# A feed-forward stage on eight cores: weights of the first quarter in borrowed buffers, statistics row tile by row tile

## The chip, the cores and the metric

The kernel runs on the 8 cores of one Trainium2 chip. Each core works on its own 4 of the 32 batch entries; nothing passes between cores. The metric is the device time in microseconds of the slowest core.

## The reference

```python
x = x + 0.5 * ffn(layernorm(x), w_gate, w_up, w_down)
x = x + attn(layernorm(x), ...)          # a long convolution and three 1024x1024 layers
x = x + 0.5 * ffn(layernorm(x), w_gate, w_up, w_down)

def ffn(x, w_gate, w_up, w_down):        # x (32, 2048, 1024), inner width 4096
    gate = silu(bitlinear(x, w_gate))
    up = bitlinear(x, w_up)
    return bitlinear(gate * up, w_down)
# bitlinear(x, w): each row of x scaled to 127 by its largest magnitude and rounded,
# w rounded to -1, 0, 1 times its mean magnitude, then x @ w.T
```

## The kernel before

The work runs in five parts: the weights are quantized and transposed to DRAM, then comes the first feed-forward (FFN) pass, the convolution, the gated layers of the attention part and the second FFN pass. Both FFN passes are `ffn_phase`; the first also writes a normalized copy for the attention part (`emit_ln`). Only `ffn_phase` changes.

A core has 8192 rows of 1024. `ffn_phase` takes them in 16 mega tiles of 512 rows (m), each of 4 row tiles of 128 rows (r). Instructions are listed by hand: `s.do` and `s.dma` append to the list of one engine, and each engine runs its list in order and waits for the semaphores named. So an instruction that waits holds up all that stands behind it on its engine. `s.dma("sync", ...)` goes through SP's queue, `"scalar"` through ScalarE's (all transposes), `"gpsimd"` through POOL's. Each queue has 8 semaphores in turn, so a DMA also waits for the one eight before it.

One mega tile goes as follows.

- `buildA_load` (line 483) loads x into one of two halves of f_x.
- `buildA_red` (491): VectorE takes sum, maximum and minimum of each row, ScalarE the sum of squares with `accum_out`. `buildA_stats` (505): scale and offset of the layernorm with the quantization, for all four row tiles at once in 128x4 operations, with one Sqrt on ScalarE. `buildA_q` (537): ScalarE applies them (543), VectorE rounds in two steps (544, 545) into f_u, a single buffer of one row tile, and ScalarE issues the transpose of f_u into f_q1T. The next row tile's write to f_u waits for that transpose to have landed (`u_free`).
- `buildB` (555): gate and up product, by quarters of the inner width (oq 0 to 3). A quarter needs 2 MB of wgT and 2 MB of wuT. f_wb holds four slots of 2 MB: even quarters use slots 0 and 1, odd ones 2 and 3. For each row tile 32 matmuls (579, 580) fill two PSUM tiles, ScalarE takes Silu (583), VectorE multiplies into f_pr (585). There are four PSUM tiles of 128x1024, so two row tiles are in flight.
- `rounds` (595), after the last quarter: the largest magnitude of a row of f_pr (599), then for four blocks ScalarE and VectorE round (610, 611), and four transposes bring the row tile into four of the sixteen tiles f_qT0 to f_qT15.
- `buildC` (640): down projection, 64 matmuls for each row tile (658), against the 8 MB of wdT that take all four slots (loaded in two halves, `twd1` once quarter 2 is done, `twd2` once quarter 3 is). VectorE adds the residual (662, the "residual add" below), which frees the PSUM tile, and POOL's queue stores the row tile.

Work for the next mega tile is hung behind the residual adds of this one (`post_r`): behind add 0 the reductions of row tiles 0 and 1, behind add 1 those of 2 and 3, behind add 2 `buildA_stats` and the quantization of row tiles 0 and 1, behind add 3 that of 2 and 3. Quarter 0's loads for the next mega tile wait until row tile 3 of the down projection has left slots 0 and 1, quarter 1's until the down projection ends.

```python
hooks = {0: [lambda m=m: buildA_red(m + 1, 0), lambda m=m: buildA_red(m + 1, 1)],
         1: [lambda m=m: buildA_red(m + 1, 2), lambda m=m: buildA_red(m + 1, 3)],
         2: [lambda m=m: buildA_stats(m + 1), lambda m=m: buildA_q(m + 1, 0), lambda m=m: buildA_q(m + 1, 1)],
         3: [lambda m=m: buildA_q(m + 1, 2), lambda m=m: buildA_q(m + 1, 3)]}
```

## Time and profile before

| what | us |
|---|---|
| median of 2 runs (12378.32 to 12408.21) | 12393.27 |
| the profiled execution | 12383.54 |
| its span, slowest core (core 3) | 12382.0 |
| spans of the 8 cores | 12256.0 to 12382.0 |
| PE busy | 6941.3 (56%) |
| VectorE busy | 3958.0 (32%) |
| ScalarE busy | 2254.8 (18%) |

The profile is of one execution, and its rows are those of core 3. The first FFN pass runs from about 880 to 5030 us of the span, the second from about 8300 to the end. PE is TensorE's matmul stream, DVE VectorE, ACT ScalarE, ACTq and SPq their DMA issues. Mean granted clock of TensorE: 0.802 on this core.

### The profile page before, as it was taken

To read this page: it belongs to the slowest core of one execution; us is meant where nothing else is said; L and a number is where in the kernel's file an instruction comes from. 1 tells how busy PE (TensorE), PEld (TensorE's weight loads), DVE (VectorE), ACT (ScalarE), POOL (GpSimd) and SP (SyncE) were. 2 spreads that over 40 slices of the span, in tenths; PEclk is the share of its full clock that TensorE was granted. 3 is DMA by queue.
4 is the path that set the end of the run, shared out by engine and by line. 5 is a ranking of instruction groups with operands and counts; after the bars stand their busy time and mean duration, and the time that the engine had idled before them with its cause. 6 is when DMAs were issued, how large, how long until landed. Compare 5 with 4: busy or idle time off the path is not lost. (4 is left out here: it accounts for less than half of the span.)

```text
span 12382.0 us, 89316 instructions; the slowest of 8 cores (12256.0 to 12382.0 us)
## 1 busy us (share of the span) xinstructions
PE 6941.3 (56%) x30210; PEld 3064.1 (25%) x30210; DVE 3958.0 (32%) x6746; ACT 2254.8 (18%) x2221; POOL 439.5 (4%) x646
## 2 busy tenths in 40 slices
PE   0006666676676766333344444447667766667667
PEld 0003323232232322221211111113223332323223
DVE  2413333333343333445341111222233223332233
ACT  2102222232222322000001111111122111211121
POOL 0000000000000000121200000000000000000000
PEclk9998888888888888655567777768888888888888
DMA  5644444545545444322322222234445444454444
GB/s 154 180 116 127 151 132 128 151 140 143 135 134 142 140 143 129 88 75 81 77 87 60 85 68 62 62 93 133 139 133 143 146 133 124 136 148 133 139 133 119
DMA packets 1143384, 1498.83 MB, mean 121 GB/s; under 512 B 1026520, under 2 KB 1026521, under 8 KB 1091996
## 3 DMA queue, kind: packets, MB, share of 16 engines
q1 hardware_dynamic: 72236, 1009.10, 23.0%
q10 hardware_dynamic: 1006912, 250.01, 13.1%
q0 software_dynamic: 63792, 234.00, 5.8%
q8 instruction: 253, 4.15, 0.1%
q14 instruction: 191, 1.56, 0.0%
HBM read 1076.71 MB, written 166.46 MB: 100 GB/s over the span
## 5 line engine op out<-in xcount | busy, mean ns | idle before, releaser
L579 PE MATMUL pp<-f_wb,f_q1T 128*128 128x512 bf16 x8192 | 3228.8, 394 | 2402.3 <-DMA f_q1T<-f_u 1293.6
L580 PE MATMUL pp<-f_wb,f_q1T 128*128 128x512 bf16 x8192 | 3221.3, 393 | 0.0
L658 PE MATMUL pp<-f_wb,f_qT 128*128 128x512 bf16 x8192 | 1832.1, 388 | 596.9 <-DVE f_pr L585 596.9
L585 DVE SCALAR_TENSOR_TENSOR f_pr<-pp,f_au,f_sl 128x1024 bf16<-128x1024 f32 x512 | 657.4, 1284 | 3320.1 <-ACT f_sl L583 3320.1
L579 PEld LDWEIGHTS pp<-f_wb,f_q1T 128*128 128x128 bf16 x8192 | 826.7, 101 | 3486.6 <-issue 2593.5
L658 PEld LDWEIGHTS pp<-f_wb,f_qT 128*128 128x128 bf16 x8192 | 813.4, 100 | 1615.6 <-issue 690.8
L583 ACT ACTIVATE f_sl<-pp,f_ag 128x1024 bf16<-128x1024 f32 x512 | 570.0, 1113 | 2992.7 <-PE pp L580 2411.1
L580 PEld LDWEIGHTS pp<-f_wb,f_q1T 128*128 128x128 bf16 x8192 | 824.4, 101 | 1026.7 <-issue 128.3
L610 ACT ACTIVATE f_sv<-f_pr,p_mag,f_s 128x1024 f32<-128x1024 bf16 x512 | 634.8, 1240 | 1186.6 <-DVE f_s L602 721.1
L931 PE MATMUL pp<-a_w,a_pT 128*128 128x512 bf16 x1024 | 378.4, 551 | 756.5 <-DMA a_pT<-a_gg 756.5
L781 PE MATMUL pp<-c_Ur,c_tp 128*128 128x32 bf16 x2048 | 286.5, 215 | 586.0 <-DMA c_tp<-kpad 559.0
L912 PE MATMUL pp<-a_w,a_uT 128*128 128x512 bf16 x1024 | 413.0, 403 | 284.1 <-DMA a_cT<-a_cv 213.4
L611 DVE TENSOR_SCALAR f_pr<-f_sv 128x1024 bf16<-128x1024 f32 x512 | 355.4, 694 | 673.0 <-ACT f_sv L610 673.0
L599 DVE TENSOR_REDUCE f_t<-f_pr 128x1 f32<-128x4096 bf16 x128 | 565.2, 4415 | 7.4 <-DVE f_pr L585 0.5
L786 DVE CAST c_Ur<-pp 128x32 bf16<-128x32 f32 x2048 | 347.7, 410 | 518.4 <-PE pp L781 516.3
L913 PE MATMUL pp<-a_w,a_cT 128*128 128x512 bf16 x1024 | 411.7, 402 | 0.0
L543 ACT ACTIVATE f_sv<-f_x,f_B,f_A 128x1024 f32<-128x1024 f32 x128 | 158.7, 1240 | 1243.3 <-DVE f_x L662 619.2
L931 PEld LDWEIGHTS pp<-a_w,a_pT 128*128 128x128 bf16 x1024 | 130.9, 132 | 1004.0 <-issue 982.9
L781 PEld LDWEIGHTS pp<-c_Ur,c_tp 128*128 128x128 bf16 x2048 | 212.6, 104 | 660.6 <-issue 613.4
L545 DVE TENSOR_SCALAR f_u<-f_sv 128x1024 bf16<-128x1024 f32 x128 | 88.8, 694 | 868.2 <-DMA f_q1T<-f_u 854.2
L915 ACT ACTIVATE a_gg<-a_t 128x1024 bf16<-128x1024 f32 x64 | 67.6, 1056 | 1156.8 <-DVE a_t L914 1134.6
L934 DVE TENSOR_TENSOR a_t<-pp,a_bb 128x1024 f32<-128x1024 f32 x64 | 78.4, 1225 | 611.0 <-PE pp L931 592.5
(170 smaller groups left out, 3800.9 us busy)
## 6 DMA issues: line engine op xcount, KB each, us to landing
f_wb<-wgT SPq DMA_DIRECT2D x128, 2048.0 KB, 11.1
f_wb<-wuT SPq DMA_DIRECT2D x128, 2048.0 KB, 16.9
f_wb<-wdT SPq DMA_DIRECT2D x64, 4096.0 KB, 12.9
c_tp<-kpad POOLq DMA_DIRECT2D x256, 256.0 KB, 4.1
f_x<-x SPq DMA_DIRECT2D x16, 2048.0 KB, 8.6
x1b<-f_x POOLq DMA_DIRECT2D x64, 512.0 KB, 4.6
a_x<-x1b SPq DMA_DIRECT2D x8, 4096.0 KB, 13.2
x2b<-a_x POOLq DMA_DIRECT2D x64, 512.0 KB, 2.9
```

Source lines behind the costliest of these rows:

```text
L579: mm1 = s.do("tensor", lambda e, l=lhs, rh=rhs_g, p=pg, h=half, j=j: e.matmul(p[:, h * 512:(h + 1) * 512], l, rh, start=(j == 0), stop=(j ...
L580: mmt = s.do("tensor", lambda e, l=lhs, rh=rhs_u, p=pu, h=half, j=j: e.matmul(p[:, h * 512:(h + 1) * 512], l, rh, start=(j == 0), stop=(j ...
L583: sv1 = s.do("scalar", lambda e, p=pg, c0=c0: e.activation(s_sl[:, :], p[:, :], AF.Silu, scale=st_ag[:, c0:c0 + 1]), [mmt] + ([sl_tok[0]] ...
L585: pv1 = s.do("vector", lambda e, p=pu, c0=c0, pc=pcol: e.scalar_tensor_tensor(out=s_pr[:, pc:pc + 1024], in0=p[:, :], scalar=st_au[:, c0:c ...
L599: f1 = s.do("vector", lambda e, c0=c0, r=r: e.reduce_max(st_t1[:, c0:c0 + 1], s_pr[:, r * INNER:(r + 1) * INNER], AX, apply_absolute_value ...
L610: g1 = s.do("scalar", lambda e, pc=pc, c0=c0: e.activation(s_sv[:, :], s_pr[:, pc:pc + 1024], AF.Identity, bias=p_mag[:, 0:1], scale=st_s2 ...
L611: g6 = s.do("vector", lambda e, pc=pc: e.tensor_scalar(out=s_pr[:, pc:pc + 1024], in0=s_sv[:, :], scalar1=-MAGIC, scalar2=None, op0=ALU.ad ...
L658: last_mm = s.do("tensor", lambda e, q=r * 4 + ib, k=k, p=pd, h=half, i2=i2: e.matmul(p[:, h * 512:(h + 1) * 512], s_qTl[q][:, k * 128:(k ...
L781: a = s.do("tensor", lambda e, h=h, buf=buf, hi=hi, pb=pb, off=off: e.matmul(pb[:, off:off + 32], s_tp[:, buf * 1024 + hi * 128:buf * 1024 ...
L912: mmg = s.do("tensor", lambda e, l=lu, p=pG, j=j, h=half: e.matmul(p[:, h * 512:(h + 1) * 512], l, a_w[:, j * 1024 + h * 512:j * 1024 + (h ...
L913: mms_ = s.do("tensor", lambda e, l=lc, p=pS2, j=j, h=half: e.matmul(p[:, h * 512:(h + 1) * 512], l, a_w[:, 8192 + j * 1024 + h * 512:8192 ...
L931: mmf = s.do("tensor", lambda e, q=qs_, p=pF, h=half, j=j: e.matmul(p[:, h * 512:(h + 1) * 512], a_pT[:, q * 1024 + j * 128:q * 1024 + (j ...
```

## The change

- **Quarter 0's weights.** They no longer use f_wb. A new `o0_load` puts wgT's quarter 0 into the upper half of f_pr and wuT's into f_qT0 to f_qT7, as one load of 2 MB and eight of 256 KB on SP's queue. For the next mega tile it is issued behind the hooks of add 1 and waits for all transposes out of f_pr's upper half, and for the down projection of row tiles 0 and 1, which read f_qT0 to 7. Quarters 1 to 3 use the slots as before, so slots 0 and 1 now go from wdT straight to quarter 2.
- **f_pr's layout.** To have a free half, its columns are ordered by quarter and then row tile, no longer by row tile and then quarter. A row tile's largest magnitude is therefore taken in four pieces of 1024 columns and a fifth small one.
- **Statistics.** `buildA_red`, `buildA_stats` and `buildA_q` become one function `buildA_rt` for one row tile, with 128x1 operations, its own Sqrt, and a fourth reduction on VectorE in place of `accum_out`. Row tiles 0 and 1 are hung behind add 0, 2 and 3 behind add 1; nothing behind adds 2 and 3.

```diff
-                st_sq = sbp("f_sq2", [128, 8])
+                st_sq = sbp("f_sq2", [128, 1])
...
-                def buildA_red(m, r):
+                def buildA_rt(m, r):
...
-                    a1 = s.do("vector", lambda e, xs=xs, c0=c0: e.reduce_sum(st_m1[:, c0:c0 + 1], xs, AX), [tx], "vv")
-                    a2 = s.do("vector", lambda e, xs=xs, c0=c0: e.reduce_max(st_t1[:, c0:c0 + 1], xs, AX), [tx], "vv")
-                    a3 = s.do("vector", lambda e, xs=xs, c0=c0: e.tensor_reduce(st_t2[:, c0:c0 + 1], xs, AX, ALU.min), [tx], "vv")
-                    sq = s.do("scalar", lambda e, xs=xs, c0=c0: e.activation(s_sq2[:, :], xs, AF.Square, accum_out=st_sq[:, c0:c0 + 1]), [tx, sv_free], "sv")
-                    sv_free = sq
-                    st.setdefault("red", {})[r] = [a1, a2, a3, sq]
-
-                def buildA_stats(m):
-                    st = state[m]
-                    cs = (m % 2) * 4
-                    c4w = slice(cs, cs + 4)
-                    reds = [t for r in range(RP2) for t in st["red"][r]]
-                    V = lambda fn, waits: s.do("vector", fn, waits, "vv")
-                    b1 = V(lambda e: e.tensor_scalar(out=st_m1[:, c4w], in0=st_m1[:, c4w], scalar1=1.0 / H, scalar2=None, op0=ALU.mult), reds)
...
-                    b3a = V(lambda e: e.tensor_mul(st_B[:, c4w], st_m1[:, c4w], st_m1[:, c4w]), [b1])
-                    b3 = V(lambda e: e.tensor_sub(st_B[:, c4w], st_B[:, c4w], st_sq[:, c4w]), [b3a, b2])
-                    b4 = s.do("scalar", lambda e: e.activation(st_B[:, c4w], st_B[:, c4w], AF.Sqrt, bias=p_eps[:, 0:1], scale=-1.0), [b3, t_eps], "sv")
-                    b5 = V(lambda e: e.reciprocal(st_r1[:, c4w], st_B[:, c4w]), [b4])
...
-                def buildA_q(m, r):
-                    bo = bufof(m) * RP2 * 1024
-                    st = state[m]
-                    nonlocal prev_svr, u_free
...
-                    e1 = s.do("scalar", lambda e, xs=xs, c0=c0: e.activation(s_sv[:, :], xs, AF.Identity, bias=st_B[:, c0:c0 + 1], scale=st_A[:, c0:c0 + 1]), [st["c9"], prev_svr], "sv")
-                    eM = s.do("vector", lambda e: e.tensor_scalar(out=s_sv[:, :], in0=s_sv[:, :], scalar1=MAGIC, scalar2=None, op0=ALU.add), [e1], "vv")
-                    e6 = s.do("vector", lambda e: e.tensor_scalar(out=s_u[:, :], in0=s_sv[:, :], scalar1=-MAGIC, scalar2=None, op0=ALU.add), [eM, st["dd"][r]] + ([u_free] if u_free else []), "vv")
-                    prev_svr = e6
-                    tq = s.dma("scalar",
-                               AP(s_q1T, bo + r * 1024, [[2 * RP2 * 1024, 128], [128, 8], [1, 128]]),
-                               AP(s_u, 0, [[1024, 128], [128, 8], [1, 128]]),
-                               [e6] + ([q1Tfree[bufof(m)]] if q1Tfree[bufof(m)] else []), tr=True)
-                    u_free = tq
-                    st["q1T"][r] = tq
-                    st["prod"][r] = []
+                    nonlocal sv_free, prev_svr, u_free
...
+                        a1 = s.do("vector", lambda e, xs=xs, c0=c0: e.reduce_sum(st_m1[:, c0:c0 + 1], xs, AX), [tx], "vv")
+                        a2 = s.do("vector", lambda e, xs=xs, c0=c0: e.reduce_max(st_t1[:, c0:c0 + 1], xs, AX), [tx], "vv")
+                        a3 = s.do("vector", lambda e, xs=xs, c0=c0: e.tensor_reduce(st_t2[:, c0:c0 + 1], xs, AX, ALU.min), [tx], "vv")
+                        sq = s.do("scalar", lambda e, xs=xs: e.activation(s_sq2[:, :], xs, AF.Square), [tx, sv_free], "sv")
+                        a4 = s.do("vector", lambda e: e.reduce_sum(st_sq[:, :], s_sq2[:, :], AX), [sq], "vv")
+                        sv_free = a4
+                        b1 = s.do("vector", lambda e, c0=c0: e.tensor_scalar(out=st_m1[:, c0:c0 + 1], in0=st_m1[:, c0:c0 + 1], scalar1=1.0 / H, scalar2=None, op0=ALU.mult), [a1], "vv")
+                        b2 = s.do("vector", lambda e: e.tensor_scalar(out=st_sq[:, :], in0=st_sq[:, :], scalar1=1.0 / H, scalar2=None, op0=ALU.mult), [a4], "vv")
+                        b3 = s.do("vector", lambda e, c0=c0: e.scalar_tensor_tensor(out=st_B[:, c0:c0 + 1], in0=st_m1[:, c0:c0 + 1], scalar=st_m1[:, c0:c0 + 1], in1=st_sq[:, :], op0=ALU.mult, op1=ALU.subtract), [b1, b2], "vv")
+                        b4 = s.do("scalar", lambda e, c0=c0: e.activation(st_B[:, c0:c0 + 1], st_B[:, c0:c0 + 1], AF.Sqrt, bias=p_eps[:, 0:1], scale=-1.0), [b3, t_eps], "sv")
+                        b5 = s.do("vector", lambda e, c0=c0: e.reciprocal(st_r1[:, c0:c0 + 1], st_B[:, c0:c0 + 1]), [b4], "vv")
...
+                        c9 = s.do("vector", lambda e, c0=c0: e.scalar_tensor_tensor(out=st_B[:, c0:c0 + 1], in0=st_m1[:, c0:c0 + 1], scalar=-1.0, in1=st_A[:, c0:c0 + 1], op0=ALU.mult, op1=ALU.mult), [c8, b1, b4], "vv")
+                        d1 = s.do("vector", lambda e, c0=c0: e.tensor_scalar(out=st_t1[:, c0:c0 + 1], in0=st_t1[:, c0:c0 + 1], scalar1=1.0 / 127.0, scalar2=None, op0=ALU.mult), [c5, c8], "vv")
+                        d2 = s.do("vector", lambda e, c0=c0: e.tensor_mul(st_ag[:, c0:c0 + 1], st_t1[:, c0:c0 + 1], p_mw[:, 0:1]), [d1], "vv")
+                        d3 = s.do("vector", lambda e, c0=c0: e.tensor_mul(st_au[:, c0:c0 + 1], st_t1[:, c0:c0 + 1], p_mw[:, 1:2]), [d1], "vv")
+                        e1 = s.do("scalar", lambda e, xs=xs, c0=c0: e.activation(s_sv[:, :], xs, AF.Identity, bias=st_B[:, c0:c0 + 1], scale=st_A[:, c0:c0 + 1]), [c9, prev_svr], "sv")
+                        eM = s.do("vector", lambda e: e.tensor_scalar(out=s_sv[:, :], in0=s_sv[:, :], scalar1=MAGIC, scalar2=None, op0=ALU.add), [e1], "vv")
+                        e6 = s.do("vector", lambda e: e.tensor_scalar(out=s_u[:, :], in0=s_sv[:, :], scalar1=-MAGIC, scalar2=None, op0=ALU.add), [eM, d3] + ([u_free] if u_free else []), "vv")
+                        prev_svr = e6
+                        tq = s.dma("scalar",
+                                   AP(s_q1T, bo + r * 1024, [[2 * RP2 * 1024, 128], [128, 8], [1, 128]]),
+                                   AP(s_u, 0, [[1024, 128], [128, 8], [1, 128]]),
+                                   [e6] + ([q1Tfree[bufof(m)]] if q1Tfree[bufof(m)] else []), tr=True)
+                        u_free = tq
+                        st["q1T"][r] = tq
+                        st["prod"][r] = []
...
+                        if oq == 0:
+                            wload = st["w0g"] + st["w0u"]
+                        else:
+                            sl_g, sl_u = (0, 1) if oq % 2 == 0 else (2, 3)
...
+                            wload = [tg, tu]
...
-                                    rhs_g = s_wb[:, sl_g * 8192 + j * 1024 + half * 512: sl_g * 8192 + j * 1024 + (half + 1) * 512]
-                                    rhs_u = s_wb[:, sl_u * 8192 + j * 1024 + half * 512: sl_u * 8192 + j * 1024 + (half + 1) * 512]
-                                    w0 = ([st["q1T"][r], tg, tu] + ptok(pgi) + ptok(pui) + prod_guard.get(m, [])) if (j == 0 and half == 0) else []
+                                    if oq == 0:
+                                        rhs_g = s_pr[:, 8192 + j * 1024 + half * 512: 8192 + j * 1024 + (half + 1) * 512]
+                                        rhs_u = s_qTl[j][:, half * 512:(half + 1) * 512]
+                                    else:
+                                        rhs_g = s_wb[:, sl_g * 8192 + j * 1024 + half * 512: sl_g * 8192 + j * 1024 + (half + 1) * 512]
+                                        rhs_u = s_wb[:, sl_u * 8192 + j * 1024 + half * 512: sl_u * 8192 + j * 1024 + (half + 1) * 512]
+                                    w0 = ([st["q1T"][r]] + wload + ptok(pgi) + ptok(pui) + prod_guard.get(m, [])) if (j == 0 and half == 0) else []
...
+                            if oq == 0:
+                                if r == RP2 - 1:
+                                    for j_ in range(8):
+                                        qT_tok[j_] = mmt
+                            else:
+                                wslot_tok[sl_g] = mmt
+                                wslot_tok[sl_u] = mmt
...
-                            pcol = r * INNER + oq * 1024
+                            pcol = oq * RP2 * 1024 + r * 1024
...
-                    f1 = s.do("vector", lambda e, c0=c0, r=r: e.reduce_max(st_t1[:, c0:c0 + 1], s_pr[:, r * INNER:(r + 1) * INNER], AX, apply_absolute_value=True), st["prod"][r], "vv")
+                    fqs = []
+                    for q_ in range(4):
+                        fqs.append(s.do("vector", lambda e, c0=c0, r=r, q_=q_: e.reduce_max(st_mx[:, c0 * 4 + q_:c0 * 4 + q_ + 1], s_pr[:, q_ * RP2 * 1024 + r * 1024:q_ * RP2 * 1024 + (r + 1) * 1024], AX, apply_absolute_value=True), [st["prod"][r][q_]], "vv"))
+                    f1 = s.do("vector", lambda e, c0=c0: e.reduce_max(st_t1[:, c0:c0 + 1], st_mx[:, c0 * 4:c0 * 4 + 4], AX), fqs, "vv")
...
-                        pc = r * INNER + hh * 1024
+                        pc = hh * RP2 * 1024 + r * 1024
...
+
+                def o0_load(mn, stm):
+                    wt = ([stm["tbs"][r_][ib_] for r_ in range(RP2) for ib_ in (2, 3)]
+                          if stm is not None else [])
+                    g = s.dma("sync", AP(s_pr, 8192, [[RP2 * INNER, 128], [1, 8192]]),
+                              AP(wgT, 0, [[8192, 128], [1, 8192]]), wt)
+                    us = []
+                    for j in range(8):
+                        us.append(s.dma("sync", s_qTl[j][:, :],
+                                        AP(wuT, j * 1024, [[8192, 128], [1, 1024]]),
+                                        ([qT_tok[j]] if qT_tok[j] else []) + wt))
+                    state[mn]["w0g"] = [g]
+                    state[mn]["w0u"] = us
...
                 buildA_load(0)
+                o0_load(0, None)
                 for r0_ in range(RP2):
-                    buildA_red(0, r0_)
-                buildA_stats(0)
-                for r0_ in range(RP2):
-                    buildA_q(0, r0_)
+                    buildA_rt(0, r0_)
...
-                        hooks = {0: [lambda m=m: buildA_red(m + 1, 0), lambda m=m: buildA_red(m + 1, 1)],
-                                 1: [lambda m=m: buildA_red(m + 1, 2), lambda m=m: buildA_red(m + 1, 3)],
-                                 2: [lambda m=m: buildA_stats(m + 1), lambda m=m: buildA_q(m + 1, 0), lambda m=m: buildA_q(m + 1, 1)],
-                                 3: [lambda m=m: buildA_q(m + 1, 2), lambda m=m: buildA_q(m + 1, 3)]}
+                        hooks = {0: [lambda m=m: buildA_rt(m + 1, 0), lambda m=m: buildA_rt(m + 1, 1)],
+                                 1: [lambda m=m: buildA_rt(m + 1, 2), lambda m=m: buildA_rt(m + 1, 3),
+                                     lambda m=m: o0_load(m + 1, state[m])]}
```

VectorE, end of mega tile 0's down projection and start of mega tile 1, before (first pass; the digit at a name's end that is not part of it is its buffer, pp0 to pp3 are the PSUM tiles, 544 and 545 are the two rounding steps, 662 the residual add):

```order
L532 TENSOR_TENSOR f_au1<-f_t11,p_mw 128x1
L544 TENSOR_SCALAR f_sv1<-f_sv1 128x1024
L545 TENSOR_SCALAR f_u1<-f_sv1 128x1024
L544 TENSOR_SCALAR f_sv1<-f_sv1 128x1024
L545 TENSOR_SCALAR f_u1<-f_sv1 128x1024
L662 SCALAR_TENSOR_TENSOR f_x1<-pp3,f_be1,f_x1 128x1024
L544 TENSOR_SCALAR f_sv1<-f_sv1 128x1024
L545 TENSOR_SCALAR f_u1<-f_sv1 128x1024
```

The add of pp3 stands behind the second f_u write, that is behind the landing of one transpose. The same engine and place now (523 and 524 are the rounding steps, 670 the residual add, 577 the first product of quarter 0):

```order
L521 TENSOR_TENSOR f_au1<-f_t11,p_mw 128x1
L523 TENSOR_SCALAR f_sv1<-f_sv1 128x1024
L524 TENSOR_SCALAR f_u1<-f_sv1 128x1024
L670 SCALAR_TENSOR_TENSOR f_x1<-pp2,f_be1,f_x1 128x1024
L670 SCALAR_TENSOR_TENSOR f_x1<-pp3,f_be1,f_x1 128x1024
L577 SCALAR_TENSOR_TENSOR f_pr1<-pp1,f_au1,f_sl1 128x1024
```

The f_u write in the third row is the fourth of the mega tile, so the adds of pp2 and pp3 now stand behind the landing of three transposes. SP's queue from the second half of mega tile 0's wdT on, before:

```order
L78 DMA f_wb1<-wdT 128x16384
L78 DMA f_wb1<-wgT 128x8192
L78 DMA f_wb1<-wuT 128x8192
L78 DMA f_wb1<-wgT 128x8192
L78 DMA f_wb1<-wuT 128x8192
```

and now:

```order
L78 DMA f_wb1<-wdT 128x16384
L78 DMA f_pr1<-wgT 128x8192
L78 DMA f_qT01<-wuT 128x1024
L78 DMA f_qT11<-wuT 128x1024
```

Six more such loads (f_qT2 to f_qT7) follow, then the 2 MB loads of quarters 1 and 2 into f_wb. Before, quarter 0's two loads went to f_wb and quarter 1's stood right behind them.

## Rows read from the trace of the kernel before

**Rows 1.** PE's waits, second FFN pass: us in total, times, longest us

```profile
PE pp L579 <- DMA f_q1T<-f_u: 440.6, 15, 36.0
PE pp L579 <- DMA f_wb<-wuT: 359.7, 16, 22.9
PE pp L658 <- DVE f_pr L585: 296.1, 16, 18.7
```

**Rows 2.** The same view, first FFN pass

```profile
PE pp L579 <- DMA f_q1T<-f_u: 853.0, 17, 419.7
```

**Rows 3.** Busy time by stretch: gap between mega tiles, gap in quarter 3

```profile
core 3: us, PE busy (x) PEld busy (x) DVE busy (x) ACT busy (x) POOL busy (x), PEclk, DMA share, GB/s
8561.00:8595.00 34.00, 0.00 (x0) 0.00 (x0) 0.74 (x2) 0.00 (x0) 0.00 (x0) 0.56 0.70 165
8681.00:8703.00 22.00, 0.00 (x0) 0.00 (x0) 1.28 (x1) 1.06 (x1) 0.00 (x0) 0.58 0.92 381
```

**Rows 4.** Timeline of PE, from the second pass's first mega tile to its second

```profile
8503.27 9.08 PE L658 MATMUL pp<-f_wb,f_qT 128*128 128x512 bf16 x33 [18.57 <-DVE f_pr L585]
...
8516.72 43.76 PE L658 MATMUL pp<-f_wb,f_qT 128*128 128x512 bf16 x202
8595.15 0.59 PE L579 MATMUL pp<-f_wb,f_q1T 128*128 128x512 bf16 x1 [34.67 <-DMA f_q1T<-f_u]
```

**Rows 5.** Timeline of DVE, same gap

```profile
8532.83 1.28 DVE L662 SCALAR_TENSOR_TENSOR f_x<-pp,f_be,f_x 128x1024 f32<-128x1024 f32 x1
8534.02 1.21 DVE L498 TENSOR_REDUCE f_m<-f_x 128x1 f32<-128x1024 f32 x1
8535.15 1.21 DVE L499 TENSOR_REDUCE f_t<-f_x 128x1 f32<-128x1024 f32 x1
...
8552.39 0.18 DVE L516 RECIPROCAL f_r<-f_B 128x4 f32<-128x4 f32 x1 [1.77 <-ACT f_B L515]
...
8557.17 0.69 DVE L545 TENSOR_SCALAR f_u<-f_sv 128x1024 bf16<-128x1024 f32 x1 [0.17 <-DVE f_sv L544]
...
8594.68 0.69 DVE L545 TENSOR_SCALAR f_u<-f_sv 128x1024 bf16<-128x1024 f32 x1 [33.26 <-DMA f_q1T<-f_u]
```

**Rows 6.** Timeline of ACT, same gap

```profile
8530.94 5.39 ACTq L76 DMA_TRANSPOSE f_qT<-f_pr  x4
...
8550.69 1.28 ACT L515 ACT_TABLE_LOAD   x1 [9.33 <-DVE f_B L514]
...
8554.96 1.24 ACT L543 ACTIVATE f_sv<-f_x,f_B,f_A 128x1024 f32<-128x1024 f32 x1 [2.67 <-DVE f_t L527]
8558.00 1.33 ACTq L76 DMA_TRANSPOSE f_q1T<-f_u  x1
```

**Rows 7.** Costliest groups of the page, and a DMA issue's median us to landing

```profile
L599 DVE TENSOR_REDUCE f_t<-f_pr 128x1 f32<-128x4096 bf16 x128 | 565.2, 4415 | 7.4 <-DVE f_pr L585 0.5
...
f_q1T<-f_u ACTq DMA_TRANSPOSE x128, 3.2
```

**Rows 8.** Chain that ended last: one ACT issue; shortest and longest f_q1T transpose of the gaps

```profile
8488.85 8.83 ACTq L76
...
9584.57 17.87 DMA f_q1T<-f_u
...
10335.73 38.01 DMA f_q1T<-f_u
```

**Rows 9.** Timeline of SP's DMA issues

```profile
8560.62 0.32 SPq L78 DMA_DIRECT2D f_wb<-wgT  x1
8561.04 0.48 SPq L78 DMA_DIRECT2D f_wb<-wuT  x1
8625.68 0.32 SPq L78 DMA_DIRECT2D f_wb<-wgT  x1
...
8681.82 0.37 SPq L78 DMA_DIRECT2D f_wb<-wuT  x1
```

**Rows 10.** DMA queues while a_w is loaded in 2 KB pieces, 6343 to 6366 us

```profile
q1 hardware_dynamic: 3122, 6.30, 82.1%
```

53 lines of the change are left out of this document (18 added, 35 removed).

## The prediction

> **What bounds the kernel now.** I read the list of PE's waits first, one feed-forward (FFN) pass at a time. In the second pass PE waits 440.6 us for the transposes of the quantized input (f_q1T), 359.7 us for weights (wuT) and 296.1 us for f_pr at the start of the down projection [rows 1]. In the first pass the f_q1T wait is 853.0 us, of which one wait of 419.7 us is the kernel's own preparation [rows 2]; the other 433.3 us and the 440.6 us belong to the 30 changes from one mega tile to the next, 29.1 us each. The table of stretches shows that in such a gap TensorE does nothing for 34 us while the DMA engines are 70% busy, and in the weight gap they are 92% busy [rows 3]. So transfers decide, not engine work.
>
> Then the gap itself, in the timelines. Count time from the start of the down projection, T = 8503.3; its last matmul ends at 8560.5, T+57.2, which I call E; the next mega tile's gate matmuls start at 8595.15, E+34.7 [rows 4]. VectorE quantizes row tile 0 at 8557.17, ScalarE issues its transpose at 8558.00, and VectorE gets to write f_u again only at 8594.68, because f_u is a single buffer and the transpose has landed only then [rows 5, 6]. Alone such a transpose lands 3.2 us after its issue [rows 7]; in this gap it takes 17.9 to 38.0 us [rows 8]. Beside it run four weight loads of 2 MB, the last two issued at E+0.1 and just after [rows 9]. The order of the next kernel decides which transposes meet such loads.
>
> **The change, step by step.**
>
> *Quarter 0's weights.* They leave the two ring slots and go into f_pr's upper half and f_qT0 to 7, as one 2 MB load and eight of 256 KB. They wait for the last transposes out of f_pr's upper half: these are issued by 8536.33 [rows 6] and land about 3.2 us later; SP can go at T+38. 6.30 MB in 2 KB pieces kept the 16 engines busy for 82.1% of a 23 us window, so 0.33 MB/us [rows 10]; 4.2 MB is some 12.6 us. They land at T+51 to T+53 if nothing disturbs them, before E. PE's row tile 0 of the next mega tile can then start at E: its own transpose, its weights and its two PSUM tiles (freed by the first two residual adds) are there. That hides one of four row tiles: 32 matmuls at 0.216 us (202 in 43.76 us), 6.9 us; the whole quarter took 30.5 us, from 8595.15 to the load that its last matmul releases at 8625.68, so four such and 2.8 us of lower clock after the idle time [rows 4, 9].
>
> *The loads behind them.* Both slots are free at E, so quarters 1 and 2 load together: 8 MB from E+0.1 on. 8 MB without transposes beside them take 22 us: the gap 8681 to 8703 [rows 3, 9].
>
> *Statistics.* Four batched chains of 128x4 become four serial ones of 128x1, hung behind the first and second residual add. The first add is at 8532.83, T+29.6 [rows 5]; each partial maximum is 1.13 us behind the last and 1.21 long, so four and a small fifth take 4.87 us where one takes 4.42 [rows 5, 7], and two of them stand ahead: T+30.5. Three reduces; ScalarE's Square comes only when its transposes are issued, T+34.0 [rows 6], so the fourth reduce ends at 36.4; three small steps, table load and Sqrt (8550.69 to 8552.39, 1.7 us), reciprocal to Identity 2.3 (2.57 less one step), Identity to the second rounding 2.2 [rows 5, 6]: f_u at T+43.4, transpose 0 issued at T+44.2. The next three add 10.75 us each (0.6 + 3.4 + 1.6 + 0.7 + 2.3 + 2.2), as VectorE runs one chain behind the other: transpose 1 is issued at T+55.0 = E-2.2, transpose 2 at E+10, and the third chain's f_u could be written at E+20. The residual adds of row tiles 2 and 3 stand behind the fourth chain, and PE's row tile 1 needs their PSUM tiles: 3.2 us after the fourth f_u write (0.6, 1.2, 1.3 and the hand-over). This is the wait that takes the old one's place. Queued behind it on VectorE are both adds and the first two products, on ScalarE the first Silu.
>
> *What transpose 2 costs.* It meets the second half of the 8 MB. Bounds: lone, 3.2 us (then the chain decides, E+20), and the bulk's end, E+22, plus all of the 20 us by which transposes and loads hold each other up today (38.0 less 17.9). Today's mean is 29.1 + 2.2 = 31.3 against a least of 17.9, a hold-up of 13.4 [rows 1, 2, 8]. I take E+22 + 13.4 = E+35.4: row tile 1 starts at E+38.6, the quarter ends 23.6 us later, E+62.2. Before: 29.1 + 30.5 = E+59.6. So +2.6 us per gap although a tile and the weights were hidden.
>
> *What transpose 1 costs.* It has 2.2 us of clear road before the 8 MB; that suffices (3.2 us with 1 us of start-up of the loads) if transpose 0 landed before T+55. Transpose 0 itself falls among the 2 KB pieces of quarter 0's weights, which no row of before shows beside a transpose. Bounds: no delay, or the full hold-up. A delay over about 1.5 us beyond T+54 pushes transpose 1 into the bulk. Then it lands at E+35.4, the third and fourth chain follow (10.75), the adds (3.2): row tile 1 at E+49.4, quarter end E+73.0, +13.4 us per gap. Between the two outcomes nothing in the rows decides; I take half and half, a mean of +8.0 us in 30 gaps: +240 us.
>
> *The rest.* The longer maximum also stands in PE's wait inside quarter 3, once per mega tile: 32 x 0.45 = +14 us. The second one, ahead of the down projection, is covered: ScalarE sits in its transpose issues there until the 4 MB wdT load is through (8.83 us for one issue [rows 8]); uncovered it would be another 14. At each pass's first mega tile 14 MB instead of 10 stand ahead of the first transpose (4 MB, 10 us) and the four chains are serial with nothing beside them: bounds 0 and 45 us, I take 20 each, +40. The second slot's load for quarter 3 still waits behind wdT, so the 22 us gap stays. f_pr's new column order costs nothing that a row shows: the same bytes in pieces of the same size. The accumulating read that Square loses lies on ScalarE, which waits for VectorE on either side of it, and the fourth reduce that replaces it is counted in the chain.
>
> Sum, against the profiled execution (12,383.5 us, span 12,382.0; the median shown is 12,393.3, so 10 more): 12,383.5 + 240 + 14 + 40 = 12,677, say 12,680, 2.3% slower.
>
> A page speaks to this. The transpose's fate rests on how a DMA engine shares its time. The row shows a transpose that needs 36.6 us beside the loads [rows 5, 6]. The Trainium skill, "DMA: Bandwidth & Descriptors", section "Queues, rings and completion order", has each engine take turns between its queues by whole packets of some 9 to 17 descriptors; by that rule a transpose needs few turns and would pass the bulk soon, which is the result of the third rival below. The rows of before speak against it.
>
> **Rivals.**
>
> *Most gaps lose the race.* Transpose 0 is regularly held up by the 2 KB loads. For it: no transpose beside large loads took less than 17.9 us. Against: those loads are nearly through. 30 x 13.4 + 54 = +456: 12,840; with the hold-up at its 20 us, 6.6 more each, 13,040.
>
> *Transpose 1 always gets through, only transpose 2 is late.* For it: E-2.2 against a landing time of 3.2. Against: it has a margin of about 1.5 us. 30 x 2.6 + 54 = +132: 12,515, within 2%.
>
> *The other side: transposes pass the later loads.* Place: transpose 2, issued when SP has long issued everything, whereas today transpose and loads are issued within 3 us of each other. Price: the fourth f_u write at E+20 to E+22, row tile 1 at E+23.3 to E+25.3, quarter end E+47 to E+49, so -12.8 to -10.8 per gap: -384 to -324, +54: 12,055 to 12,115. It decides once transpose 2 lands before E+33. For it: at least one gap in the list had no hold-up. Against: the mean has 13.4.
>
> *The change does nothing*: if weights and transposes only swap places in the same bulk, the 29.1 us stay and the hidden tile pays for the adds: 12,380 to 12,450.
>
> **How the numbers follow.** Forecast (a quarter to three quarters of the gaps lose the race, 12,595 to 12,760) 0.42; most gaps lose 0.15; transpose 1 gets through or nothing changes 0.28; transposes pass 0.15. A measurement can tell about 2% (248 us, 12,145 and 12,641) from no change. Slower by over 2%: 0.15 and 0.34 of the forecast's 0.42, 0.49. Within: 0.28 and 0.08, 0.36. Faster: 0.15. The range leaves out the fastest rival's lower part and the worst of the first: 12,110 to 12,960; the forecast's own is 12,560 to 12,800.
>
> **What would show it.** PE's first row tile of each mega tile starts within 1 us of the down projection's end; its second starts some 38 or 49 us later and its wait is put down to a residual add or the PSUM it frees. VectorE's waits for f_q1T before writing f_u grow and appear at transpose 2, or at transpose 1 in lost gaps. The f_pr and f_qT loads end before E. The waits for wuT inside quarter 3 stay near 22 us. Wrong if PE's wait between mega tiles falls below 20 us in most gaps, or if the weights of quarter 0 land after E.

## The result and the profile after

The changed kernel takes 12,357.5 us (median of 35 runs, 12,308.5 to 12,431.1) against 12,400.5 for the kernel before (34 runs, 12,360.7 to 12,452.2). The ratio is 0.9966, with a 95% interval of 0.9953 to 0.9978: 0.34% faster, where 2.3% slower was forecast. The profiled execution has a span of 12,390.0 us on core 3, the slowest. Executions in which one die's cores ran longer at a lower granted clock are left out of every time and ratio given here and below, which leaves k8_before_hold only one of its four.

So a change that moved 4 MB of loads and a chain of statistics in every one of 30 gaps gained 43 us. PE's waits in the second FFN pass, for comparison with [rows 1]; the columns are us in total, times, longest us:

```profile
PE pp L566 <- DMA f_wb<-wuT: 394.1, 16, 28.5
PE pp L566 <- DVE f_x L670: 387.0, 22, 33.2
PE pp L666 <- DVE f_pr L577: 301.0, 16, 20.1
PE pp L566 <- DVE f_pr L577: 157.6, 17, 10.0
```

Nothing waits for f_q1T any more, and 387.0 us stand in its place, for line 670, the residual add. The first pass is alike, but its first mega tile waits longer, 443.6 us where it was 419.7 [rows 2]:

```profile
PE pp L566 <- DVE f_u L524: 443.6, 1, 443.6
...
PE pp L566 <- DVE f_x L670: 384.0, 20, 33.1
```

A gap of the changed kernel in the timelines; E, the end of the down projection, is 2219.2. First PE, to be read beside [rows 4]:

```profile
2201.81 17.43 PE L666 MATMUL pp<-f_wb,f_qT 128*128 128x512 bf16 x80
2219.07 0.38 PE L566 MATMUL pp<-f_pr,f_q1T 128*128 128x512 bf16 x1
...
2251.09 0.59 PE L566 MATMUL pp<-f_pr,f_q1T 128*128 128x512 bf16 x1 [24.95 <-DVE f_x L670]
```

Row tile 0 follows at once, row tile 1 waits 24.95 us. The timeline of DVE says for what: line 524 writes f_u for row tiles 2 and 3, and the second of the two writes waits for a transpose; behind it stand two residual adds, the last of which releases PE.

```profile
2216.34 0.69 DVE L524 TENSOR_SCALAR f_u<-f_sv 128x1024 bf16<-128x1024 f32 x1 [0.50 <-DMA f_q1T<-f_u]
...
2228.28 0.69 DVE L524 TENSOR_SCALAR f_u<-f_sv 128x1024 bf16<-128x1024 f32 x1 [0.17 <-DVE f_sv L523]
...
2247.86 0.69 DVE L524 TENSOR_SCALAR f_u<-f_sv 128x1024 bf16<-128x1024 f32 x1 [8.67 <-DMA f_q1T<-f_u]
2248.47 2.47 DVE L670 SCALAR_TENSOR_TENSOR f_x<-pp,f_be,f_x 128x1024 f32<-128x1024 f32 x2
```

The transposes' issues on ACT (the third is transpose 2, at E+9.9), and the loads of quarters 1 and 2 on SP, all four issued by E+1.8 and so well ahead of it:

```profile
2206.11 1.34 ACTq L76 DMA_TRANSPOSE f_q1T<-f_u  x1
...
2217.17 1.23 ACTq L76 DMA_TRANSPOSE f_q1T<-f_u  x1
...
2229.11 1.39 ACTq L76 DMA_TRANSPOSE f_q1T<-f_u  x1
...
2248.69 1.23 ACTq L76 DMA_TRANSPOSE f_q1T<-f_u  x1
```

```profile
2219.37 0.32 SPq L78 DMA_DIRECT2D f_wb<-wgT  x1
2219.79 0.39 SPq L78 DMA_DIRECT2D f_wb<-wuT  x1
2220.28 0.61 SPq L78 DMA_DIRECT2D f_wb<-wgT  x1
2220.98 0.50 SPq L78 DMA_DIRECT2D f_wb<-wuT  x1
```

One gap shows the pattern, not the size. For that I took the start times of the matmuls and issues of all eight cores from each trace: 30 gaps on 8 cores, 240 in all. Means in us; "to the next" is from E to the start of the next down projection, and the gap's whole period is that plus the down projection. The last column counts the gaps in which, between E and E+30, some DMA packet on SP's queue took over 4.5 us; it matters further on. The experiments' kernels are explained below.

| kernel | row tile 0 at E+ | waits inside quarter 0 | quarter 0 ends E+ | to the next | down projection | gaps with packets over 4.5 us |
|---|---|---|---|---|---|---|
| before | 26.5 | 0.7 | 57.5 | 196.7 | 57.4 | 187 |
| after | 0.3 | 24.7 | 54.9 | 193.3 | 57.4 | 3 |
| k1_hold_q2 | 0.2 | 16.4 | 47.6 | 187.5 | 58.5 | 1 |
| k2_adds_first | 0.3 | 23.1 | 54.4 | 194.0 | 58.4 | 6 |
| k3_both | 0.3 | 15.4 | 46.7 | 186.4 | 58.1 | 1 |
| k4_coincide | 0.2 | 23.9 | 54.5 | 193.5 | 58.0 | 5 |
| k6_stats_only | 5.5 | 22.4 | 60.0 | 199.8 | 58.1 | 173 |
| k7_weights_only | 3.0 | 23.2 | 57.6 | 198.5 | 57.6 | 3 |
| k10_new_behind | 2.9 | 23.6 | 57.7 | 198.7 | 57.6 | 3 |
| k12_w_2kb | 2.6 | 18.2 | 54.3 | 194.2 | 57.8 | 1 |
| k8_before_hold | 5.8 | 0.0 | 36.9 | 178.3 | 58.3 | 0 |
| k9_weights_hold | 2.7 | 0.4 | 32.1 | 170.9 | 57.7 | 0 |
| k11_hold_all | 2.8 | 0.6 | 32.0 | 170.4 | 57.4 | 0 |
| k13_before_2kb | 10.6 | 7.1 | 49.9 | 188.8 | 57.3 | 0 |

After against before: 3.4 us less from E to the next down projection, 30 times, is -102 us. The first mega tile of each pass gives most of it back. From the issue of its x load to its down projection it took 208.2 and 201.1 us before, and takes 242.8 and 230.7 after (means of the cores, passes 1 and 2): +64 us. The difference, -38 us, is the ratio.

### The profile page after: what moved, and what is told of

The parts are those of the page before. It is cut to its first block and busy times, and to the rows that moved or that the text cites. A ratio compares the mean times of both kernels' runs of the same rounds, so it can differ in the third digit from the quotient of the medians.

```text
span 12390.0 us, 93833 instructions; the slowest of 8 cores (12197.0 to 12390.0 us)
## 1 busy us (share of the span) xinstructions
PE 6943.5 (56%) x30210; PEld 3064.3 (25%) x30210; DVE 4324.3 (35%) x8666; ACT 2276.3 (18%) x2189; POOL 440.3 (4%) x646
## 5 line engine op out<-in xcount | busy, mean ns | idle before, releaser
L566 PE MATMUL pp<-f_wb,f_q1T 128*128 128x512 bf16 x6144 | 2409.0, 392 | 1101.0 <-DMA f_wb<-wuT 806.9
L567 PE MATMUL pp<-f_wb,f_q1T 128*128 128x512 bf16 x6144 | 2403.7, 391 | 0.0
L566 PE MATMUL pp<-f_pr,f_q1T 128*128 128x512 bf16 x2048 | 820.9, 401 | 1300.8 <-DVE f_x L670 770.9
L566 PEld LDWEIGHTS pp<-f_wb,f_q1T 128*128 128x128 bf16 x6144 | 617.1, 100 | 1900.9 <-issue 1223.1
L567 PE MATMUL pp<-f_qT,f_q1T 128*128 128x512 bf16 x2048 | 817.2, 399 | 0.0
L567 PEld LDWEIGHTS pp<-f_wb,f_q1T 128*128 128x128 bf16 x6144 | 615.7, 100 | 765.0 <-issue 83.0
L566 PEld LDWEIGHTS pp<-f_pr,f_q1T 128*128 128x128 bf16 x2048 | 209.2, 102 | 1588.2 <-issue 1374.9
L593 DVE TENSOR_REDUCE f_mx<-f_pr 128x1 f32<-128x1024 bf16 x512 | 587.4, 1210 | 0.0
## 6 DMA issues: line engine op xcount, KB each, us to landing
f_wb<-wuT SPq DMA_DIRECT2D x96, 2048.0 KB, 23.4
```

What stands on the lines that cost most here:

```text
L566: mm1 = s.do("tensor", lambda e, l=lhs, rh=rhs_g, p=pg, h=half, j=j: e.matmul(p[:, h * 512:(h + 1) * 512], l, rh, start=(j == 0), stop=(j ...
L567: mmt = s.do("tensor", lambda e, l=lhs, rh=rhs_u, p=pu, h=half, j=j: e.matmul(p[:, h * 512:(h + 1) * 512], l, rh, start=(j == 0), stop=(j ...
L593: fqs.append(s.do("vector", lambda e, c0=c0, r=r, q_=q_: e.reduce_max(st_mx[:, c0 * 4 + q_:c0 * 4 + q_ + 1], s_pr[:, q_ * RP2 * 1024 + r * ...
```

## Why the transposes are late: one piece for one piece

The prediction rested on how a transpose fares beside large loads. The queues' view answers it. Here are the DMA queues of core 3 in 8 us of that gap of the changed kernel, 2235 to 2243 (E+16 to E+24), with packets, MB and share of 16 engines' time; q1 is SP's queue, q10 that of the transposes:

```profile
q1 hardware_dynamic: 231, 3.28, 96.9%
q10 hardware_dynamic: 232, 0.06, 3.3%
```

And in a gap of the kernel before, 1417 to 1425:

```profile
q1 hardware_dynamic: 230, 3.24, 95.9%
q10 hardware_dynamic: 230, 0.06, 3.2%
```

The engines take turns piece by piece: one of 16 KB from the load, one of 256 B from the transpose. A transpose has 1056 such pieces, and in 8 us it got 230 in. At that pace it needs 37 us, so in practice it ends when the loads do. The Trainium skill, "DMA: Bandwidth & Descriptors", section "Queues, rings and completion order", has an engine send a whole packet of some 9 to 17 descriptors before it switches; by the counts here it is one record of the trace against one, and the measurement decides. The third rival fell for this reason. The prediction also drew the wrong conclusion from that rule: turns of several descriptors would hold for the loads' 16 KB pieces as well, so the rule by itself does not let a transpose pass.

A second thing stood in the trace of the kernel before, and I had not seen it. The same view of its core 3, at 11356 to 11364 (E+6.7 to E+14.7); the line ahead of the queues is what they moved in 40 slices:

```profile
GB/s 0 19 83 0 24 0 83 22 0 84 24 8 83 0 24 83 0 14 83 0 13 83 0 23 83 0 22 1 82 14 0 83 13 0 14 20 1236 6 83 0
DMA packets 315, 0.48 MB, mean 60 GB/s; under 512 B 290, under 2 KB 290, under 8 KB 290
...
q1 hardware_dynamic: 27, 0.41, 119.9%
q10 hardware_dynamic: 288, 0.07, 115.7%
```

The engines count as busy (the share passes 100% as packets are counted where they start), but move 0.48 MB in 8 us, where the stretch above moved 3.3. Packets of 16 KB that take 0.6 us elsewhere take 5 to 18 us here, 12 or 13 of them in such a gap on average, side by side, from about E+4 on. I call this a pause. It stands in 187 of 240 gaps before. Row tile 0 started at E+29.0 in those and at E+17.8 in the other 53. That makes 11.2 us between gaps with a pause and gaps without, and the changed kernel has pauses in 3 gaps of 240. The transpose was not issued later in the gaps with a pause (median E-2.4, against E-2.7).

One for one does not hold in a pause: above, 288 pieces of the transpose passed beside 27 of the load. From E+4 to E+14 the load got 240 pieces in and the transpose 291 in the mean of the 53 gaps without a pause, and 66 and 245 in the mean of the 187 with one. So the transpose's own pace hardly changes; a pause makes the loads last longer, and the transpose stays at that slow pace until they end.

## The experiments

Ratios are against the kernel before, run beside each group of experiments on the same chip; its median was 12,358.1 us for the first four, 12,391.8 for k6 to k9, 12,364.3 for k10 and k11, and 12,382.3 for k12 and k13. Most differences here are under 2%, so their intervals are given.

### k1_hold_q2: fewer bytes beside the transposes

```diff
                             wu_w = [wslot_tok[sl_u]] if wslot_tok[sl_u] else []
+                            if oq == 2 and m > 0:
+                                wg_w = wg_w + [st["q1T"][3]]
```

> One edit to the changed kernel: from the second mega tile of each pass on, quarter 2's 4 MB of loads also wait for the fourth transpose, so only quarter 1's 4 MB (E to about E+11) can meet transposes 2 and 3. E is the end of the down projection. Theory 'bytes': in the changed kernel transpose 2 (issued E+10) lands only when the 8 MB are through, and so the fourth write of f_u comes at about E+26. With 4 MB it lands at about E+15, the fourth write comes when its own chain is ready (E+20), row tile 1 starts at about E+24 and quarter 0 ends at about E+47 instead of E+55.7: 30 x 8.5 = 255 us off, about 12,100. Rival 'chain': the fourth chain is late by its own length whatever the loads do, quarter 0 stays at E+55 and the time at 12,360.

Measured: 12,187.9 us, ratio 0.9860 (0.9828 to 0.9892), so by the two ratios 1.1% under the changed kernel. Quarter 0 ends at E+47.6, as "bytes" said, and "chain" fell. In a gap with E at 1685.7 (core 3), SP issues quarter 1's loads at once and quarter 2's 24.5 us later, and the two residual adds come at E+21.1:

```profile
1685.81 0.32 SPq L78 DMA_DIRECT2D f_wb<-wgT  x1
...
1710.33 0.32 SPq L78 DMA_DIRECT2D f_wb<-wgT  x1
```

```profile
1706.84 2.47 DVE L672 SCALAR_TENSOR_TENSOR f_x<-pp,f_be,f_x 128x1024 f32<-128x1024 f32 x2
```

The size was half of what I expected (131 us, not 255). The gap's period is 4.7 us shorter, not 8.5: of the 7.3 us won at the end of quarter 0, 1.5 are lost by the next down projection and 1.1 inside it.

### k2_adds_first and k3_both: the residual adds out of the chain's way

```diff
-                        hooks = {0: [lambda m=m: buildA_rt(m + 1, 0), lambda m=m: buildA_rt(m + 1, 1)],
-                                 1: [lambda m=m: buildA_rt(m + 1, 2), lambda m=m: buildA_rt(m + 1, 3),
-                                     lambda m=m: o0_load(m + 1, state[m])]}
+                        hooks = {0: [lambda m=m: buildA_rt(m + 1, 0), lambda m=m: buildA_rt(m + 1, 1)],
+                                 1: [lambda m=m: o0_load(m + 1, state[m])],
+                                 3: [lambda m=m: buildA_rt(m + 1, 2), lambda m=m: buildA_rt(m + 1, 3)]}
```

> One edit to the changed kernel: the chains of row tiles 2 and 3 are hung behind the fourth residual add, no longer behind the second, so that no add stands behind a wait for f_u; the loads are as in the changed kernel. Theory 'adds': the wait of PE's row tile 1 (some 24 us in each gap) is for the PSUM tiles that the residual adds of row tiles 2 and 3 free, behind the fourth chain. It goes; row tile 1 starts at about E+7, the next wait is at row tile 2, for the PSUM tile that the first product frees behind the fourth chain, until about E+28; quarter 0 ends at about E+42 instead of E+55.7: 30 x 13.6 = 410 us off, about 11,950. Rival 'transposes': row tile 1 waits for its own transpose and would stand at E+24 all the same; 12,360.

> Both edits at once (chains of row tiles 2 and 3 behind the fourth residual add, quarter 2's loads behind the fourth transpose). If both theories hold, transpose 2 is issued at about E+12, when quarter 1's 4 MB are through, the fourth write of f_u comes at E+22.5, row tile 2 starts at E+25 and quarter 0 ends at E+39: 30 x 16.6 = 500 us off the changed kernel, about 11,860. If only the adds matter, it stands at k2_adds_first; if only the bytes matter, at k1_hold_q2.

Measured: k2 12,391.5 us, ratio 1.0050 (1.0019 to 1.0081), no gain and rather a loss; k3 12,182.6, ratio 0.9871 (0.9836 to 0.9905), the same as k1. The theory of the adds was right about row tile 1 and wrong about the time. Row tile 1 does start at once, and the wait moves to row tile 2, where line 577, the first product, now stands behind the fourth chain. PE and DVE of k2 in a gap with E at 2216.4:

```profile
2250.78 0.58 PE L566 MATMUL pp<-f_pr,f_q1T 128*128 128x512 bf16 x1 [20.61 <-DVE f_pr L577]
```

```profile
2227.80 0.69 DVE L524 TENSOR_SCALAR f_u<-f_sv 128x1024 bf16<-128x1024 f32 x1 [0.17 <-DVE f_sv L523]
...
2244.68 0.69 DVE L524 TENSOR_SCALAR f_u<-f_sv 128x1024 bf16<-128x1024 f32 x1 [5.97 <-DMA f_q1T<-f_u]
```

So the adds carry the wait, but the transpose behind the loads is its cause.

### k4_coincide: do the pauses come from starting loads with the transpose?

```diff
                         prev_svr = e6
+                        st.setdefault("e6", {})[r] = e6
...
                             wu_w = [wslot_tok[sl_u]] if wslot_tok[sl_u] else []
+                            if oq == 2 and m > 0:
+                                wg_w = wg_w + [st["e6"][2]]
```

> One edit to the changed kernel: quarter 2's loads wait until VectorE has written f_u for row tile 2, so SP issues them in the same microseconds as ScalarE issues transpose 2 (about E+10), just as quarter 1's 4 MB end. The bytes, their order and the end of the bulk (about E+22) stay as they are. Theory 'pause': in 24 of the 31 gaps of the kernel before, packets of 16 KB on up to 15 of the 16 DMA engines take 5 to 16 us instead of under 4.5, all from about E+4 on, when new 2 MB loads are started beside a transpose under way; the changed kernel has no such packet in any gap, since its transposes 2 and 3 meet loads issued long before. Then the pauses come back here, the fourth write of f_u moves from E+26 to E+33 or later and quarter 0's end from E+55.7 to E+62 or more: 200 to 300 us more, 12,550 to 12,650. Rival 'shares': the hold-up depends only on the bytes under way beside the transpose; no long packets, and 12,360 within 40 us.

Measured: 12,365.5 us, ratio 1.0002 (0.9978 to 1.0027), with pauses in 5 gaps of 240 and quarter 0 ending at E+54.5. "Shares" holds for this kernel. That starting loads together with a transpose sets off a pause is not borne out.

### k6_stats_only and k7_weights_only: each half of the change alone

k6 is the kernel before with `buildA_rt` and these hooks, and the initial calls to match:

```diff
-                        hooks = {0: [lambda m=m: buildA_red(m + 1, 0), lambda m=m: buildA_red(m + 1, 1)],
-                                 1: [lambda m=m: buildA_red(m + 1, 2), lambda m=m: buildA_red(m + 1, 3)],
-                                 2: [lambda m=m: buildA_stats(m + 1), lambda m=m: buildA_q(m + 1, 0), lambda m=m: buildA_q(m + 1, 1)],
-                                 3: [lambda m=m: buildA_q(m + 1, 2), lambda m=m: buildA_q(m + 1, 3)]}
+                        hooks = {0: [lambda m=m: buildA_rt(m + 1, 0), lambda m=m: buildA_rt(m + 1, 1)],
+                                 1: [lambda m=m: buildA_rt(m + 1, 2), lambda m=m: buildA_rt(m + 1, 3)]}
```

k7 is the changed kernel with `buildA_red`, `buildA_stats`, `buildA_q` and the hooks of before put back, and the load of quarter 0's weights behind add 1:

```diff
-                                 1: [lambda m=m: buildA_rt(m + 1, 2), lambda m=m: buildA_rt(m + 1, 3),
+                                 1: [lambda m=m: buildA_red(m + 1, 2), lambda m=m: buildA_red(m + 1, 3),
                                      lambda m=m: o0_load(m + 1, state[m])],
```

> One half of the change alone, on the kernel before: the statistics row tile by row tile (buildA_rt) behind the first and second residual add; quarter 0's weights stay in f_wb's slots, so their 4 MB run from about E-10.7 on and quarter 1's from E on; f_pr's layout and the maximum as before. Transpose 0 is issued at about E-13 and lands clear of the loads, transpose 1 (about E-1.5) meets 8 MB. Theory 'order': the gain of the change comes from having two transposes and quarter 0's weights in before the bulk; without the weights the second transpose waits for the bulk (mean E+27 as in the kernel before), the third and fourth chain and two residual adds follow in series, row tile 1 starts at E+40 or later and quarter 0 ends at E+63 or more: 30 x 6 = 180 us over the kernel before, 12,500 to 12,700. Rival 'early statistics gain by themselves': quarter 0 ends at E+50 or earlier, 12,100 to 12,300.

> The other half alone: quarter 0's weights in borrowed buffers, the new layout and the longer maximum, with the batched statistics and the hooks of the kernel before. Transpose 0 is issued at about E-2.5 and mostly gets through (transpose 1 of the changed kernel, at E-1.3, mostly does), row tile 0 starts at about E+1; transpose 1 is issued at about E+1.5, as the 8 MB start, and lands when they are through (E+22 to E+27); transposes 2 and 3 follow in 4 us each and no residual add stands behind them, so row tiles 1 to 3 run from E+27 on and quarter 0 ends at about E+50: E+57.5 less 7.5, 30 x 7.5 = 225 us under the kernel before, about 12,130, which would be better than the changed kernel. Rival 'both halves are needed': quarter 0 ends at E+57 or later and the time is that of the kernel before or worse. If packets of 5 to 16 us stand in most gaps here and not in k6_stats_only, they belong to the batched order, if in both, to transposes issued in the first microseconds of the 8 MB.

Measured: k6 12,552.5 us, ratio 1.0124 (1.0058 to 1.0191), as the theory of the order had it: quarter 0 ends at E+60.0. k7 12,505.3 us, ratio 1.0066 (1.0029 to 1.0102), so the theory missed and the rival holds: each half alone costs, the two together gain. k7's gap shows it, ACT's issues first, with E at 3062.6:

```profile
3060.65 1.28 ACTq L76 DMA_TRANSPOSE f_q1T<-f_u  x1
3065.01 1.35 ACTq L76 DMA_TRANSPOSE f_q1T<-f_u  x1
3090.52 1.23 ACTq L76 DMA_TRANSPOSE f_q1T<-f_u  x1
3094.84 1.23 ACTq L76 DMA_TRANSPOSE f_q1T<-f_u  x1
```

The batched order has only one transpose in before the 8 MB, transpose 1 takes nearly 25 us, and two more come after it. The halves complement each other in this: `buildA_rt` has two transposes landed by E+2, and the borrowed buffers keep quarter 0's own loads from standing in their way. Pauses: 173 gaps in k6, 3 in k7. So they do not go with the batched order. They are frequent in the two kernels that load quarter 0 into f_wb.

### k8_before_hold and k9_weights_hold: the loads behind the transposes

Both kernels hold quarter 1's loads for the fourth transpose, k8 on the kernel before, k9 on k7:

```diff
                         wu_w = [wslot_tok[sl_u]] if wslot_tok[sl_u] else []
+                        if oq == 1 and m > 0:
+                            wg_w = wg_w + [st["q1T"][3]]
```

> The kernel before with one edit: from the second mega tile on, quarter 1's 4 MB also wait for the fourth transpose. Theory 'bytes': what PE waited 26.5 us for in each gap was not the statistics but four transposes behind 8 MB. With quarter 0's 4 MB alone (E-10.7 to E+3) the first transpose (E-2.5) lands by about E+3, the next three in 4 us each, row tile 0 starts at about E+3, quarter 0 ends at about E+34 instead of E+57.5, and quarter 1's weights land at about E+26, before they are needed: 30 x 23 = 690 us off, 11,600 to 11,700, far more than the whole change gave. Rival 'pause': the long packets are set off by transposes beside any 2 MB load, so they come beside quarter 0's loads too; row tile 0 at E+15 to E+25, 12,100 to 12,360.

> k7_weights_only with quarter 1's loads (and with them quarter 2's, behind them on the queue) held until the fourth transpose has landed. Nothing but 2 KB stores runs beside the transposes: transpose 0 at E-2.5, the fourth at about E+10, landed by E+13; quarter 0 runs from E+1 without a wait and ends at about E+31; quarter 1's weights land at about E+25. 30 x 26 = 780 us less than the kernel before, 11,550 to 11,620. Rival: if the down projection or the second slot of quarter 3 takes it back, the time stays above 11,700, and the stretch from E to the next down projection shows where.

Measured: k8 11,912.4 us against 12,391.8, 0.961, from a single run and so without an interval (the three others took 11,789.3 to 11,840.2, so it is not a fortunate one); k9 11,663.5, ratio 0.9395 (0.9326 to 0.9463). Two added lines on the kernel before gave eleven times what the whole change gave. PE's row tile 0 in a gap of k8 with E at 1627.8, the four issues on ACT, 4.3 us apart from the second on, and quarter 1's first load on SP, at E+17.9:

```profile
1633.44 0.59 PE L581 MATMUL pp<-f_wb,f_q1T 128*128 128x512 bf16 x1 [5.59 <-DMA f_q1T<-f_u]
```

```profile
1625.83 1.33 ACTq L76 DMA_TRANSPOSE f_q1T<-f_u  x1
...
1633.80 1.23 ACTq L76 DMA_TRANSPOSE f_q1T<-f_u  x1
...
1638.12 1.23 ACTq L76 DMA_TRANSPOSE f_q1T<-f_u  x1
...
1642.44 1.23 ACTq L76 DMA_TRANSPOSE f_q1T<-f_u  x1
```

```profile
1645.71 0.32 SPq L78 DMA_DIRECT2D f_wb<-wgT  x1
```

Transpose 0 runs beside the rest of quarter 0's loads and there is no pause in any of the 240 gaps. So "pause" in its wide form (a transpose beside any 2 MB load) fell too. k8 gained 479 us in that run, not 690 or more: quarter 0 ends at E+36.9, 3 us later than expected, of the 20.6 us won there 18.4 are left at the next down projection, and the down projection takes 0.9 longer. k9 also missed its expected 11,550 to 11,620, by 43 us, though its quarter 0 ends at E+32.1, near the expected E+31.

### k10_new_behind: the trigger once more

```diff
+                    st.setdefault("e1", {})[r] = e1
...
                             wu_w = [wslot_tok[sl_u]] if wslot_tok[sl_u] else []
+                            if oq == 2 and m > 0:
+                                wg_w = wg_w + [st["e1"][2]]
```

> One edit to k7_weights_only, in which transpose 1 (E+2.8) meets quarter 1's and 2's loads (8 MB, all started by about E+3) and lands at E+28 to E+32 without long packets. Quarter 2's loads now wait for ScalarE's Identity of row tile 2, which ends some 2 us after the issue of transpose 1 (about E+5), so that the transpose has earlier loads under way and new ones are started behind it, as in the kernel before. The bytes and the end of the bulk (E+22 to E+24) stay. Theory 'trigger': this order is what sets off the packets of 5 to 16 us; they come back in most gaps, transpose 1 lands at E+35 or later, quarter 0 ends at E+63 or later, 200 to 400 us over k7_weights_only: 12,700 to 12,900. Rival 'not the order of starts': no long packets, the time of k7_weights_only within 50 us (12,505), and the trigger stays open.

Measured: 12,427.0 us, ratio 1.0045 (1.0015 to 1.0075), three gaps with pauses, transpose 1 in at E+32 as in k7. The order of starts by itself is not the trigger.

### k11_hold_all: the first mega tile, and the best version

```diff
-                            if oq == 1 and m > 0:
+                            if oq == 1:
                                 wg_w = wg_w + [st["q1T"][3]]
```

> k9_weights_hold with the same hold in the first mega tile of each pass too. Theory: what that mega tile costs more since the change (from the issue of its x load to its first down projection 208.2 and 201.1 us before, 242.8 and 230.7 after, 229.1 and 225.9 in k9_weights_hold) is mostly the 8 MB of quarters 1 and 2 beside quarter 0's loads and the transposes; without them it takes about 200 us, 25 to 30 us less in each pass, 55 us in all, 11,610. Rival: it is the chains with nothing beside them; within 5 us of k9_weights_hold in each pass, 11,660.

Measured: 11,550.7 us, ratio 0.9315 (0.9262 to 0.9368), the fastest kernel here. From the issue of the x load to the first down projection it takes 205.2 and 202.3 us, 24 less than k9 in each pass. In the changed kernel, where the loads of quarters 1 and 2 are issued at 913.5 to 915.5, the first two transposes of the first mega tile are issued 37 us apart (ACT, core 3); in k11 all four take 13 us (same core):

```profile
914.64 1.79 ACTq L76 DMA_TRANSPOSE f_q1T<-f_u  x1
951.91 1.23 ACTq L76 DMA_TRANSPOSE f_q1T<-f_u  x1
```

```profile
917.06 1.24 ACTq L76 DMA_TRANSPOSE f_q1T<-f_u  x1
921.33 1.23 ACTq L76 DMA_TRANSPOSE f_q1T<-f_u  x1
925.60 1.23 ACTq L76 DMA_TRANSPOSE f_q1T<-f_u  x1
929.87 1.23 ACTq L76 DMA_TRANSPOSE f_q1T<-f_u  x1
```

Between mega tiles (core 7, E at 2072.2) PE waits 3.23 us and then runs 27.5 of the next 28 us at a granted clock of 0.94, while SP issues quarter 1's loads only at E+17:

```profile
2075.43 0.38 PE L589 MATMUL pp<-f_pr,f_q1T 128*128 128x512 bf16 x1 [3.23 <-DVE f_u L545]
```

```profile
2076.00:2104.00 28.00, 27.53 (x121) 12.02 (x119) 9.77 (x15) 12.15 (x11) 1.08 (x2) 0.94 0.80 217
```

```profile
2089.57 0.32 SPq L78 DMA_DIRECT2D f_wb<-wgT  x1
```

### k12_w_2kb and k13_before_2kb: smaller pieces instead of later loads

k12 is k7 and k13 the kernel before, with the loads cut as follows (k12 quarters 1 and 2, k13 quarter 1 alone):

```diff
+                            if oq in (1, 2) and m > 0:
+                                wls = []
+                                for sl_, wt_, ww_ in ((sl_g, wgT, wg_w), (sl_u, wuT, wu_w)):
+                                    for j_ in range(8):
+                                        wls.append(s.dma("sync", AP(s_wb, sl_ * 8192 + j_ * 1024, [[4 * 8192, 128], [1, 1024]]),
+                                                         AP(wt_, oq * 128 * 8192 + j_ * 1024, [[8192, 128], [1, 1024]]), ww_))
```

> One edit to k7_weights_only: from the second mega tile on the loads of quarters 1 and 2 are cut into pieces of 256 KB with rows of 2 KB, no longer 16 KB; same bytes, same start. Theory 'one for one': beside the 16 KB loads a DMA engine sends one piece of a transpose (256 B) for each 16 KB piece (in 4 us at E+16 of a gap 115 to 119 of each), so the 1056 pieces of a transpose need some 36 us or the end of the loads. With rows of 2 KB some 160 of them pass in a microsecond, a transpose gets through in 6 to 8 us and transpose 1 lands at about E+10 instead of E+32, the fourth at about E+30 or earlier; quarter 0 ends at E+36 to E+42 instead of E+57.6: 30 x 18 = 540 us off, 11,900 to 12,050. Rival 'bytes': the transposes wait until the 8 MB are through whatever their pieces; 12,505, and more, since 2 KB pieces move 0.33 MB/us.

> The kernel before with quarter 1's loads alone cut into pieces of 256 KB with rows of 2 KB. Transpose 0 (E-2.5) meets what is left of quarter 0's 16 KB loads (until about E+3) and then the 2 KB ones. 'One for one': it lands at about E+9, the others in 4 to 7 us each, row tile 0 starts at about E+9 instead of E+26.5 and quarter 0 ends at about E+42: 30 x 15 = 450 us off, 11,900. Of the packets of 5 to 16 us, in 191 of 240 gaps before: if they need new 16 KB loads behind the transpose there are none; if they come whenever new loads of any kind are started beside it, they stand in most gaps and transpose 0 lands at E+20, 12,200.

Measured: k12 12,354.6 us, ratio 0.9972 (0.9946 to 0.9998), 0.9% under k7; k13 12,120.0, ratio 0.9792 (0.9753 to 0.9831), no pause in 240 gaps. The queues of k12 in 4 us of a gap, 2478.9 to 2482.9 of core 3 (q1 now 2 KB pieces):

```profile
q1 hardware_dynamic: 553, 1.00, 68.4%
q10 hardware_dynamic: 552, 0.14, 15.7%
```

One for one again, 553 to 552, and with smaller pieces each turn is shorter: a transpose gets 138 pieces in per microsecond, where beside 16 KB pieces it got 29. Both kernels moved the expected way, by less than expected: k13 by 262 us of 450, k12 by some 120 of 540, the 0.9% under k7. In k12 the issues of transposes 1 and 2 are 15 us apart (E+2.4 and E+17.8), against 30 in k7. I had reckoned with 8 at most. The 138 were a good stretch: in the mean of the 240 gaps the transposes of k12 got 896 pieces in from E+4 to E+16, 75 per microsecond, at which 1056 take 14 us. The 2 KB loads moved 2.24 MB in these 12 us, where the 16 KB loads of k7 moved 3.72.

## Why the prediction was wrong

Its map of the gap was right, and its size of the decisive wait was not. By its own steps:

- **Quarter 0's weights, row tile 0.** Right. Row tile 0 starts at E+0.3, in the mean of 240 gaps, and the weights land at E-4.5, where E-6 to E-4 was forecast.
- **The serial chains.** Right. Where the race is won, transposes 1 and 2 are issued at E-1.8 and E+10.4 (predicted E-2.2 and E+10), 12.1 us apart. The E+10 was in part luck: E-2.2 and a chain of 10.75 us give E+8.6.
- **The new wait.** Right in kind: PE's row tile 1 waits for residual adds behind the fourth write of f_u, behind transpose 2. k1 shows that the loads set its end, k2 that moving the adds alone does not help.
- **"I take E+22 + 13.4 = E+35.4."** This is the step that failed. Where transpose 1 got through (193 of 240 gaps), the fourth write of f_u came at E+26.6 and quarter 0 ended at E+52.9, not E+62.2. The 13.4 us came from the kernel before, as mean less least, from the waits of core 3. In its own trace PE's row tile 0 starts at E+29.0 in gaps with a pause and at E+17.8 without, a difference of 11.2: so most of the 13.4 goes with the pauses, and the changed kernel has next to none. (This compares gaps of one trace; no run takes away the pauses alone.) What is left of the term is 4.6 us, not 13.4.
- **"I take half and half."** Also off: transpose 1 lost the race in 47 gaps of 240, one in five, and those ended at E+63.5, not E+73.0. The two steps together made +8.0 us a gap; measured are -2.6 at the end of quarter 0, and -3.4 at the next down projection. (The forecast's E+59.6 for before was core 3's; its mean is E+59.4, that of all cores E+57.5.)
- **First mega tiles, +40.** Too small: +64. k9 and k11 split it. With the weights in borrowed buffers alone (k9) it is +20.9 and +24.8; k11's hold takes back 24 in each pass, so that part is the 8 MB in front of the transposes. The rest, 13.7 and 4.8 us from k9 to the changed kernel, comes with the serial chains; k6, which has them without the borrowed buffers, takes 13.2 and 9.7 more than before.
- **The longer maximum, +14.** Not tested by itself. VectorE's part in it rose from 565.2 us [rows 7] to 587.4, 22 us over 128 row tiles, so it is at most of that order.
- **The wait in quarter 3** stays, as said: 24.4 us before in the mean of the gaps, 23.4 after.

Of the rivals, "transpose 1 always gets through" had the mechanism of most gaps, with the same mis-sized 13.4. "Transposes pass the later loads" is refuted by the queues' counts. The sum's sign turned on that one term: with 4.6 in place of 13.4 and one lost race in five, the same sum gives 30 x (2.6 - 8.8 + 2.7) = -105 us for the gaps.

**What stays open** is what sets off the pauses. They are frequent in the two kernels that load quarter 0 into f_wb in 16 KB pieces and start quarter 1's 16 KB loads while a transpose is under way (before and k6), absent where those next loads come later (k8) or in 2 KB pieces (k13), and rare, 3 gaps of 240 each, where quarter 0 goes elsewhere (after, k7). k4 and k10 imitated the order of starts, in the changed kernel and in k7, and did not bring them back. I have no run that produces them at will.

## What to carry to other kernels

A transpose that shares the DMA engines with large loads ends when they do, however small it is, so put the small transfers that the next work needs ahead of the large ones that it does not need yet: one wait, put on a load that had 30 us to spare, was worth about 4% here, while the whole change was worth 0.3%. A difference "mean less least" taken from a trace is a price only once it is known what the slow cases have in common; look at the slow gaps and the quick ones side by side before carrying it into a sum. And test the halves of a change apart: here each alone lost 0.7 to 1.2%.

## What the runs showed of the hardware

- Between SP's load queue and the transposes' queue the engines alternate one piece for one where no pause stands: 231 to 232 and 230 to 230 with 16 KB pieces, 553 to 552 with 2 KB pieces. In a pause it was 27 to 288.
- A dozen 16 KB packets can stand for 5 to 18 us side by side, where such a packet takes 0.6 us otherwise; such a pause moved 60 GB/s in 8 us against 413 to 418 in a stretch without it, and the 187 gaps of the kernel before that had one started 11.2 us later than the other 53.
- In the same 12 us beside the transposes, E+4 to E+16, loads in 2 KB pieces moved 2.24 MB and let 896 pieces of the transposes pass (k12); loads in 16 KB pieces moved 3.72 MB and let 182 pass (k7).
